# Eight buffers in place of four for the scaled rows of an expert loop

## Chip, core and metric

The kernel runs on one core of a Trainium2 chip. The metric is the time on the device in microseconds (us), the median of several runs. The engines are named as in the profile: PE (TensorE), DVE (VectorE), ACT (ScalarE), POOL (GpSimd) and SP (SyncE, which here only starts transfers).

## What is computed

One decoder layer over 64 sequences of 64 tokens of width 128: self-attention and layer norm, a gated cross-attention and layer norm, and a feed-forward part of one shared and eight routed experts, with a last layer norm. All in float32. The change touches the feed-forward part:

```python
def _expert(x, w_up, w_down):
    h = jax.nn.gelu(jnp.einsum('bsh,hf->bsf', x, w_up), approximate=False)
    return jnp.einsum('bsf,fh->bsh', h, w_down)
...
probs = jax.nn.softmax(jnp.einsum('bsh,he->bse', x, router_w), axis=-1)
top_k_prob, top_k_idx = jax.lax.top_k(probs, K)          # K = 2 of 8
onehot = jax.nn.one_hot(top_k_idx, E_ROUTED, dtype=x.dtype)
gates = jnp.einsum('bsk,bske->bse', top_k_prob, onehot)
for e in range(E_ROUTED):
    y = _expert(x, routed_up[e], routed_down[e])
    routed_out = routed_out + gates[..., e:e + 1] * y
return shared_out + routed_out + x                        # then the layer norm
```

## The kernel before

Each of the 4096 tokens goes to its two experts only. While the cross-attention and the shared expert run, POOL scatters every token's row (128 numbers, the gate, and the number of the row where the result belongs) into the table `slots` in HBM, one region for each expert: 64 indirect transfers of 128 rows (`scatter`, L554). Some of these are left when the expert loop begins and are issued inside it. DVE works out, from the counts of tokens of each expert, which tile of 128 rows belongs to which expert and where it lies.

The expert loop then goes over 71 tiles of 128 rows: 24 pairs of tiles with one expert each (tiles 0 to 47), and 23 tiles that go alone (48 to 70). For a pair `p`:

- SP loads its two tiles from `slots` into two of the 16 row buffers `xr` (L384). From the ninth pair on a row buffer is used again, and SP first waits for the scatters that read it (L388, `sc_y`).
- PE transposes the tiles (L1483), ACT and DVE split the result and the weights into a high and a low part (L991 and L987 on ACT, L2095 and L2091 on DVE), PE multiplies by the up-weights in three passes (L1493 to L1495), ACT applies the gelu (L996), and PE multiplies by the down-weights into `bank[6]` and `bank[7]` (L1506, 16 matmuls a pair, 8 for each tile), one step of the pipeline later each. The single tiles use L1464 and L1474 in their place.
- DVE scales each tile by its gates from PSUM into one of four buffers `yr` in SBUF (`y_out`, L2085). It waits for `y_ps`, the count of finished down-projections, and, from tile 4 on, for `sc_y[t % 4]`, the landing of the scatter that read the buffer last.
- POOL waits for `y_ok` and scatters the 128 scaled rows into the table `routed` in HBM (`rows_out`, L658). Its landing adds 16 to `sc_y[t % 4]`. Between the scatters of the first tiles POOL issues the routing scatters that are left (L554), one after every second tile.

PE writes `bank[6]` or `bank[7]` again only when the scaling of the tile before in that bank is done (`y_ok`). The order on every engine is written out by hand; an engine takes its instructions one after another, so that a wait holds everything behind it on that engine. On DVE a step of a pair is: `rows_low` (L2095), in steps 2 to 9 a part of the tables for the single tiles, `y_out` of the first tile, `w_low` (L2091), `y_out` of the second tile.

At two places SP waits for all `sc_y` counters before it loads the results back from `routed` for the sum of a token's two experts (L425): once for the first 56 tiles, and once for all 71. The sums, the last layer norm and the store (L434) follow.

DVE counts its own steps with `Steps`: an instruction adds one to a semaphore and the next waits for it. There are three such counters there: `vsteps` at the start, `bsteps` in the cross-attention, `rsteps` in the routing.

Of the kernel before, what the change touches and what calls it, by code (L numbers as in the profile page):

```python
# [13 lines left out]
B, S, D = 64, 64, 128  # L14
# [11 lines left out]
SLOT_TILES = FILL_TILES - 1  # L26
# [6 lines left out]
FIRST_LATE = 2 * MATES + E  # L33
BY_ACT = FIRST_LATE + 2
BY_DVE_SUMS = EG - 2
NP = 8
IN_B = 21
IN_LOOP = IN_B + 32
ROW = D + 2
GATE, DEST = D, D + 1  # L40
# [24 lines left out]
def pause(eng, sem, value, passed):  # L65

    eng.wait_ge(sem, value)
    eng.sem_inc(passed, 1)
# [7 lines left out]
def decoder_layer(nc, x, ctx_in, w_qk, w_v, w_out, b_out, conv, w_ig, b_ig, w_fg, b_fg, ln_w,  # L76
# [3 lines left out]
    def sb(name, shape, dt=F32):  # L80
        return es.enter_context(nc.sbuf_tensor(name, shape, dt))

    def sem(name):
        return es.enter_context(nc.semaphore(name))

    pair = es.enter_context(nc.psum_tensor("pair", [P, 2, 512], F32))
    bank = [pair[:, n, :] for n in range(2)]
# [71 lines left out]
    qblk = [sb(f"qblk{n}", [P, 2 * GT, NH, S]) for n in range(2)]  # L159
# [13 lines left out]
    rh = [sb(f"rh{n}", [P, 2, NH, S]) for n in range(2)]  # L173
# [62 lines left out]
    shT = [qblk[a][:, :, :, :].rearrange("p n h s -> p (n h s)").rearrange("p (c w) -> p c w", w=W) for a in range(2)]  # L236
    NX = 2 * NP
    xr = [zbuf[:, n * ROW:(n + 1) * ROW] for n in range(NX)]
    yr = [rh[0][:, :, :, :].rearrange("p a h s -> p (a h s)")[:, n * D:(n + 1) * D] for n in range(4)]
    xrT = cT[0][:, 0:2 * P].rearrange("p (a d) -> p a d", a=2)  # L240
    wst = [a[:, :, :].rearrange("p a b -> p (a b)") for a in (decay, cmat)]
    wst_hi, wst_lo = ([w[:, 4 * q:4 * q + 4, :].rearrange("p a b -> p (a b)") for q in range(2)] for w in (wq_hi, wq_lo))
# [13 lines left out]
    res_ok stat_ok mv_ok lnv_ok rstd_ok x1_ok asteps cs_ok x1T_ps x1T_ok cT_ps cT_ok g_ps  # L256
    vc_ps nrm_ok nsq_ok fabs_ok fexp_ok flog_ok igsteps rh_ok mrow_ok emx_ok floor_ok qblk_ok
    vals_ok vald_ok dd_ps decay_ok c_ok u_ps h_ok hsq_ok hva_ok hn_ok hln_ok hrs_ok res1_ok mv1_ok
    rstd1_ok x2_ok bsteps x2T_ps lg_ps lg_ok lmax_ok lexp_ok tokb_ok lnd_ok fl_ps hlw_ok
    tk_ok x2e_ok shift_ok rsteps hotb_ok rank_ps cum_ok slot_ok cnt_ok toff_ok iota_ok  # L260
    pre_ok mask_ok shu_ps sh_ok shd_ps shk_ps base_ok xr_ps xrT_ok up_ps wst_ok hT_ok y_ps y_ok passed_pool
    passed_dve keys_ok passed_pe mv2_ok rstd2_ok fina_ok find_ok tot_ps stored st_out early_ok wsa_ok""".split()
    s = {n: sem(n) for n in names}
    ld_xr = [sem(f"ld_xr{n}") for n in range(NP)]
    sc_y = [sem(f"sc_y{n}") for n in range(4)]
    ld_y = [sem(f"ld_y{n}") for n in range(EG)]
    scat = [sem(f"scat{n}") for n in range(NR)]
    al_ok = [sem(f"al_ok{k}") for k in range(GT)]
# [42 lines left out]
    def _(sp):  # L311
# [69 lines left out]
        def load_pair(p, m):  # L381
            row = sp.value_load(toffi[0:1, bass.ds(p, 1)], min_val=0, max_val=E * REG - 2 * P)
            both = zbuf[:, 2 * m * ROW:(2 * m + 2) * ROW].rearrange("p (a r) -> p a r", a=2)
            sp.dma_start(both, slots[bass.ds(row, 2 * P), :].rearrange("(a p) r -> p a r", p=P)).then_inc(ld_xr[m], 16)  # L384

        def pair_again(i, m):
            for n in (2 * m, 2 * m + 1):
                sp.wait_ge(sc_y[n % 4], 16 * (4 * i - 3 + n // 4))  # L388
            load_pair(i * NP + m, m)

        def pair_loop(lo, hi):
            with sp.Fori(lo, hi) as i:
                for m in range(NP):
                    pair_again(i, m)

        def load_alone(t):
            n = t % NX
            sp.wait_ge(sc_y[n % 4], 16 * ((t - NX) // 4 + 1))
            row = sp.value_load(toffi[0:1, t - MATES:t - MATES + 1], min_val=0, max_val=E * REG + (SLOT_TILES - 1) * P)
            sp.dma_start(xr[n][:, :], slots[bass.ds(row, P), :]).then_inc(ld_xr[n // 2], 16)  # L400

        sp.wait_ge(s["toff_ok"], 1)
        for b in range(NR // 2):
            sp.wait_ge(scat[b], 16 * 2 * RT)
        for m in range(NP):
            load_pair(m, m)
# [5 lines left out]
        sp.wait_ge(scat[NR - 2], 16 * 2 * RT)  # L412
        pair_loop(PAIRS[0] // NP, PAIRS[1] // NP)
        sp.wait_ge(s["toff_ok"], 3)
# [4 lines left out]
        for t in range(2 * MATES, SLOT_TILES):  # L419
            load_alone(t)  # L420
# [7 lines left out]
        def result_out(g):  # L428
            r = slice(g * GT, g * GT + GT)
            if A_TILES[g] > 0:  # L430
                sp.wait_ge(s["fina_ok"], a_done(g))
            if A_TILES[g] < GT:
                sp.wait_ge(s["find_ok"], d_done(g))
            sp.dma_start(out_tok[:, r, :], fin[:, r, :]).then_inc(s["stored"], 16)  # L434
        for n in range(4):
            sp.wait_ge(sc_y[n], 16 * len(range(n, FIRST_LATE, 4)))
        sp.wait_ge(s["base_ok"], NG)
        for g in range(EG):
            if g >= 3:
# [1 line left out]
            sums_in(g, y0e, fin)  # L441
        for g in (2, 0):
            result_out(g)
        for n in range(4):
            sp.wait_ge(sc_y[n], 16 * len(range(n, SLOT_TILES, 4)))
        for g in range(EG, NG):
            sums_in(g, y0, y1)
        for g in (3, 1, 5, 4, 6, 7):
# [5 lines left out]
    def _(pool):  # L454
        st = Steps(pool, s["const_p"])
# [67 lines left out]
        for q in range(2):  # L523
            for k in range(GT):
                r = slice(k * HR, k * HR + 2 * NH)
# [5 lines left out]
        def weighted(g):  # L531
            pool.wait_ge(s["h_ok"], 2 * g + 2)
            if g > 0:
                pool.wait_ge(s["res1_ok"], g)
            pool.tensor_tensor(hlw[:, :, :].rearrange("p (k h) d -> p k (h d)", k=GT),
                               hst[g % 2][:, :, :].rearrange("p (k h) d -> p k (h d)", k=GT),
                               lnw[:, :].unsqueeze(1).broadcast_to([P, GT, D]), ALU.mult).then_inc(s["hlw_ok"], 1)
# [72 lines left out]
        def in_shared(g):  # L610
            first = IN_B + 2 + 4 * (g - 1)
            pool.wait_ge(s["shu_ps"], FC * g + 2)
            scatter(first)
            pool.wait_ge(s["shu_ps"], FC * g + FC)
            scatter(first + 1)
            pool.wait_ge(s["shk_ps"], 3 * (g - 1) + 2)
            scatter(first + 2)
            pool.wait_ge(s["shd_ps"], g)
            scatter(first + 3)
# [15 lines left out]
        weighted(NG - 1)  # L635
        first = IN_B
        pool.wait_ge(s["shu_ps"], FC + 2)
# [18 lines left out]
        def rows_out(t, n):  # L656
            pause(pool, s["y_ok"], t + 1, s["passed_pool"])
            pool.indirect_dma_start(routed, bass.IndirectOffsetOnAxis(ap=xr[n][:, :].bitcast(I32)[:, DEST:DEST + 1], axis=0),  # L658
                                    yr[n % 4][:, :], None).then_inc(sc_y[n % 4], 16)
        for t in range(2 * NX):  # L660
            rows_out(t, t % NX)
            if t % 2 == 0 and IN_LOOP + t // 2 < 2 * NT:
# [918 lines left out]
    def _(dve):  # L1581
        tt, tsc, stt = dve.tensor_tensor, dve.tensor_scalar, dve.scalar_tensor_tensor
# [3 lines left out]
        st = Steps(dve, s["vsteps"])  # L1586
# [156 lines left out]


        dve.wait_ge(s["const_p"], N_CONST)
        bst = Steps(dve, s["bsteps"])
        def score(g, k):
            t = GT * g + k
            dve.wait_ge(s["decay_ok"], t + 1)
# [48 lines left out]
        def x2_out(g):  # L1798
            layernorm(g, s["mv1_ok"], s["rstd1_ok"], res, tok[:, g * GT:g * GT + GT, :], s["x2_ok"])

        r = Steps(dve, s["rsteps"])
        full = [P, RT, E]
        first_expert = io_e[:, :].unsqueeze(1).broadcast_to(full)

# [273 lines left out]
                pause(dve, s["up_ps"], t - 1, s["passed_dve"])  # L2078
            dve.tensor_copy(wst[n % 2], wup[:, bass.ds(e * FF, FF)]).then_inc(s["wst_ok"], 1)

        def y_out(t, n, times):
            dve.wait_ge(s["y_ps"], t + 1)
            if not (isinstance(t, int) and t < 4):
                dve.wait_ge(sc_y[n % 4], 16 * times)
            tsc(yr[n % 4][:, :], bank[6 + n % 2][:, 0:D], xr[n % NX][:, GATE:GATE + 1], None,  # L2085
                ALU.mult).then_inc(s["y_ok"], 1)

        def w_low(p, q):
# [8 lines left out]
        def pair_step(p, m, i):  # L2097
            known = isinstance(p, int)
            rows_low(p, m % 2)
            if known and 2 <= p < 10:  # L2100
                alone_part(p - 2)
            if not known or p >= 2:
                t, n = 2 * p - 4, 2 * m - 4
                y_out(t, n, t // 4 if known else 4 * i + n // 4)
            if not known or p >= 1 and p + 1 < MATES:
                w_low(p + 1, (m + 1) % 2)
            if known and p + 1 == MATES:
                w_out(2 * MATES, 0)
            if not known or p >= 2:
                y_out(t + 1, n + 1, (t + 1) // 4 if known else 4 * i + (n + 1) // 4)  # L2110
        dve.wait_ge(s["ld_wup"], 16)
        w_low(0, 0)
        rows_low(0, 0)
# [6 lines left out]
            pair_step(p, p % NP, p // NP)  # L2120
        first = 2 * MATES
        x_out(first, first)
        y_out(first - 4, first - 4, (first - 4) // 4)
        w_out(first + 1, first + 1)
        y_out(first - 3, first - 3, (first - 3) // 4)
        x_out(first + 1, first + 1)
        y_out(first - 2, first - 2, (first - 2) // 4)
        y_out(first - 1, first - 1, (first - 1) // 4)

        def early_add(q):  # L2130
            if q % 2 == 0:
# [22 lines left out]
        for t in range(first + 2, SLOT_TILES):  # L2154
            if t < BY_ACT:
                w_out(t, t)
            x_out(t, t)
            q = t - first_sum
            if 0 <= q < 2 * BY_DVE_SUMS:
                early_add(q)  # L2160
            if 0 <= q - 1 < 2 * BY_DVE_SUMS:
                early_mean(q - 1)
            y_out(t - 2, t - 2, (t - 2) // 4)
            if 0 <= q < 2 * BY_DVE_SUMS:
                early_total(q)
                early_stats(q)
        early_mean(2 * BY_DVE_SUMS - 1)
        y_out(SLOT_TILES - 2, SLOT_TILES - 2, (SLOT_TILES - 2) // 4)
        y_out(SLOT_TILES - 1, SLOT_TILES - 1, (SLOT_TILES - 1) // 4)

        def statistics(g):
            dve.wait_ge(s["tot_ps"], g - BY_DVE_SUMS + 1 if g < EG else 2 + 2 * (g - EG) + 2)
# [54 lines left out]
```

## Time and profile before

| | us |
|---|---|
| median of 3 runs | 445.69 |
| lowest and highest | 444.54 to 446.45 |
| span of the profiled execution | 470.2 |
| PE, DVE, ACT, POOL busy in it | 437.5, 315.0, 295.0, 189.0 |
| expert loop in it, from the first scaling to the last | 305.9 to 451.7 |

The profile is one execution. For it there is the span from its first to its last instruction, and no time of its own beside it; its span is 24.5 us over the median of the runs. Start times below are us from the start of the span. Durations of matmuls are modelled, and a row "x16" merges 16 instructions that follow one another. "Idle before, releaser" says for how long an engine had nothing to do before an instruction and what ended it; "issue" is time in which it waited for nothing that the profile shows, and "remote" is a release that the profile can't put down to an instruction or a transfer.

### The profile page before, as it was taken

To read this page: it belongs to the slowest core of one execution; us is meant where nothing else is said; L and a number is where in the kernel's file an instruction comes from. 1 tells how busy PE (TensorE), PEld (TensorE's weight loads), DVE (VectorE), ACT (ScalarE), POOL (GpSimd) and SP (SyncE) were. 2 spreads that over 40 slices of the span, in tenths; PEclk is the share of its full clock that TensorE was granted. 3 is DMA by queue.
4 is the path that set the end of the run, shared out by engine and by line. 5 is a ranking of instruction groups with operands and counts; after the bars stand their busy time and mean duration, and the time that the engine had idled before them with its cause. 6 is when DMAs were issued, how large, how long until landed. Compare 5 with 4: busy or idle time off the path is not lost.

```text
span 470.2 us, 14331 instructions
## 1 busy us (share of the span) xinstructions
PE 437.5 (93%) x5094; PEld 375.8 (80%) x5095; DVE 315.0 (67%) x999; ACT 295.0 (63%) x649; POOL 189.0 (40%) x220
## 2 busy tenths in 40 slices
PE   8999999999998999999989999989778999899994
PEld 7688888888877667766658999978767998799963
DVE  5678888888888789887864787455434434343974
ACT  5678777867675989877648853444344554136654
POOL 5622022016200122227575655456656555545430
PEclk9999999999999999979798999998999999989999
DMA  4352324900000052111121252112212222224536
GB/s 124 93 148 57 101 54 114 238 25 2 3 25 1 26 185 89 47 44 46 58 64 58 64 130 70 52 45 77 70 56 72 76 68 75 77 58 158 194 100 197
DMA packets 47774, 38.11 MB, mean 81 GB/s; under 512 B 5104, under 2 KB 40944, under 8 KB 47712
## 3 DMA queue, kind: packets, MB, share of 16 engines
q1 hardware_dynamic: 42672, 27.64, 21.5%
q0 software_dynamic: 4320, 8.92, 5.6%
q8 instruction: 40, 0.66, 0.6%
q10 hardware_dynamic: 720, 0.72, 0.5%
q14 instruction: 22, 0.18, 0.1%
HBM read 19.30 MB, written 16.34 MB: 76 GB/s over the span
## 4 chain that ended last, share of the span: by engine, by line
PE 66%; DVE 15%; ACT 6%; issue 6%; another core or an unknown queue 5%; DVEq 1%; DMA 1%; ACTq 0%
PE bank L1419 6%; PE bank L1506 6%; PE bank L1464 5%; PE bank L1474 5%; PE bank L1292 3%; PE bank L1314 3%; PE bank L1295 3%; DVE negmax L1650 2%; DVE prob L1647 2%; PE bank L1132 2%; PE bank L1079 2%; PE bank L1122 2%; PE bank L1081 2%; PE bank L1080 2%
## 5 line engine op out<-in xcount | busy, mean ns | idle before, releaser
L658 POOL DMA_INDIRECT routed<-rh,zbuf x71 | 71.7, 1010 | 66.1 <-DVE rh L2085 41.3
L2085 DVE TENSOR_SCALAR rh<-bank,zbuf 128x128 f32<-128x128 f32 x71 | 24.7, 348 | 55.9 <-remote 23.9
L1506 PE MATMUL bank<-wdn,prob 128*128 x384 | 50.9, 283 | 9.6 <-DVE rh L2085 7.7
L1506 PEld LDWEIGHTS bank<-wdn,prob 128*128 128x128 f32 x384 | 46.4, 194 | 12.7 <-issue 9.0
L996 ACT ACTIVATE prob<-bank 128x512 f32<-128x512 f32 x48 | 27.6, 597 | 33.1 <-PE bank L1495 15.9
L554 POOL DMA_INDIRECT slots<-zbuf,slot x32 | 31.4, 982 | 23.7 <-PE bank L1419 9.1
L554 POOL DMA_INDIRECT slots<-tkr,slot x32 | 31.5, 984 | 14.9 <-issue 7.2
L1493 PE MATMUL bank<-xT_hi,wq_hi 128*128 128x256 f32 x96 | 30.0, 313 | 1.5 <-issue 1.0
L981 ACT ACTIVATE prob<-bank 128x512 f32<-128x512 f32 x23 | 13.6, 597 | 27.1 <-PE bank L1464 26.4
L1419 PEld LDWEIGHTS bank<-sdn,qblk 128*128 128x128 f32 x256 | 29.7, 192 | 0.5
L1419 PE MATMUL bank<-sdn,qblk 128*128 128x128 f32 x256 | 29.9, 275 | 0.0
L691 ACT ACTIVATE prob<-prob 128x512 f32<-128x512 f32 x32 | 20.2, 631 | 14.9 <-DVE prob L1651 14.8
L1495 PE MATMUL bank<-xT_lo,wq_hi 128*128 128x256 f32 x96 | 28.0, 292 | 0.4 <-issue 0.4
L2091 DVE TENSOR_TENSOR wq_lo<-wup,wq_hi 128x512 fp32r<-128x512 f32 x24 | 16.6, 693 | 17.5 <-ACT wq_hi L987 10.5
L1494 PE MATMUL bank<-xT_hi,wq_lo 128*128 128x256 f32 x96 | 27.8, 290 | 0.3 <-issue 0.3
L1079 PE MATMUL bank<-xT_hi,wq_hi 128*128 128x512 f32 x64 | 27.9, 435 | 0.0
L1474 PE MATMUL bank<-wdn,prob 128*128 x184 | 25.4, 282 | 2.3 <-ACT prob L981 2.1
L1314 PEld LDWEIGHTS bank<-vals,cmat 64*64 64x64 f32 x512 | 18.1, 139 | 9.9 <-issue 9.9
L1474 PEld LDWEIGHTS bank<-wdn,prob 128*128 128x128 f32 x184 | 23.2, 198 | 2.6 <-issue 2.6
L1081 PE MATMUL bank<-xT_lo,wq_hi 128*128 128x512 f32 x64 | 25.2, 394 | 0.0
L1080 PE MATMUL bank<-xT_hi,wq_lo 128*128 128x512 f32 x64 | 25.0, 390 | 0.0
L1651 DVE TENSOR_TENSOR prob<-prob,negmax 128x512 f32<-128x512 f32 x32 | 23.3, 729 | 1.1
(348 smaller groups left out, 1202.9 us busy)
## 6 DMA issues: line engine op xcount, KB each, us to landing
slots<-x2T SPq DMA_DIRECT2D x8, 585.0 KB, 5.4
zbuf<-slots SPq DMA_DIRECT2D x24, 130.0 KB
tkr<-in_x SPq DMA_DIRECT2D x8, 256.0 KB, 2.9
cs<-in_ctx SPq DMA_DIRECT2D x8, 256.0 KB, 2.8
wup<-in_L_ffn_routed_up SPq DMA_DIRECT2D x1, 2048.0 KB, 9.4
zbuf<-tkr SPq DMA_DIRECT2D x8, 256.0 KB
out_x<-x2T SPq DMA_DIRECT2D x8, 256.0 KB
tkr<-routed SPq DMA_DIRECT2D x6, 256.0 KB
```

The lines of the kernel that those rows point to most:

```text
L554: pool.indirect_dma_start(slots, bass.IndirectOffsetOnAxis(ap=slot[:, k, t:t + 1], axis=0), (tkr, tk1)[k][:, t, :], None).then_inc(scat[g ...
L658: pool.indirect_dma_start(routed, bass.IndirectOffsetOnAxis(ap=xr[n][:, :].bitcast(I32)[:, DEST:DEST + 1], axis=0), yr[n % 4][:, :], None) ...
L1079: mm(bank[4 + h % 2][:, :], wq_hi[:, h, :], xh[:, :], start=True, stop=False)
L1080: mm(bank[4 + h % 2][:, :], wq_lo[:, h, :], xh[:, :], start=False, stop=False)
L1081: mm(bank[4 + h % 2][:, :], wq_hi[:, h, :], xl[:, :], start=False, stop=True).then_inc(s["z_ps"], 1)
L1314: m = mm(bank[5 + k // 2][r, c:c + 33], cmat[r, k % 2, h * S:(h + 1) * S], vals[q][r, k, h, :], start=True, stop=True)
L1419: m = mm(bank[4 + g % 2][:, k * D:(k + 1) * D], shT[g % 2][:, c, k * P:(k + 1) * P], sdn[:, c, :], start=(c == 0), stop=(c == FC - 1))
L1474: m = mm(bank[6 + n % 2][:, 0:D], hT[:, n % 2, c * P:(c + 1) * P], wdn[:, bass.ds(e * (FC * D) + c * D, D)], start=(c == 0), stop=(c == FC ...
L1493: mm(u, wst_hi[q][:, k], xp_hi[q], start=True, stop=False)
L1494: mm(u, wst_lo[q][:, k], xp_hi[q], start=False, stop=False)
L1495: m = mm(u, wst_hi[q][:, k], xp_lo[q], start=False, stop=True)
L1506: m = mm(bank[6 + a][:, 0:D], hTp[:, q, c // 2, c % 2, a, :], wdn[:, bass.ds(e * (FC * D) + c * D, D)], start=(c == 0), stop=(c == FC - 1))
```

## The change

The scaled rows get eight buffers of 128 columns in `qblk[0]`, which the loop does not use otherwise, in place of four in `rh[0]`. Each has a semaphore for its landing, so there are eight `sc_y` in place of four; the waits of DVE, SP and POOL count by eight. To make room among the semaphores, `bsteps` and `rsteps` go, and their steps are counted on `vsteps`.

```diff
+NY = 8
...
-    yr = [rh[0][:, :, :, :].rearrange("p a h s -> p (a h s)")[:, n * D:(n + 1) * D] for n in range(4)]
+    yr = [qblk[0][:, :, :, :].rearrange("p n h s -> p (n h s)")[:, n * D:(n + 1) * D] for n in range(NY)]
...
-    sc_y = [sem(f"sc_y{n}") for n in range(4)]
+    sc_y = [sem(f"sc_y{n}") for n in range(NY)]
...
         def pair_again(i, m):
             for n in (2 * m, 2 * m + 1):
-                sp.wait_ge(sc_y[n % 4], 16 * (4 * i - 3 + n // 4))
+                sp.wait_ge(sc_y[n % NY], 16 * (2 * i - 1 + n // NY))
             load_pair(i * NP + m, m)
...
             n = t % NX
-            sp.wait_ge(sc_y[n % 4], 16 * ((t - NX) // 4 + 1))
+            sp.wait_ge(sc_y[n % NY], 16 * ((t - NX) // NY + 1))
...
-        for n in range(4):
-            sp.wait_ge(sc_y[n], 16 * len(range(n, FIRST_LATE, 4)))
+        for n in range(NY):
+            sp.wait_ge(sc_y[n], 16 * len(range(n, FIRST_LATE, NY)))
...
-        for n in range(4):
-            sp.wait_ge(sc_y[n], 16 * len(range(n, SLOT_TILES, 4)))
+        for n in range(NY):
+            sp.wait_ge(sc_y[n], 16 * len(range(n, SLOT_TILES, NY)))
...
             pool.indirect_dma_start(routed, bass.IndirectOffsetOnAxis(ap=xr[n][:, :].bitcast(I32)[:, DEST:DEST + 1], axis=0),
-                                    yr[n % 4][:, :], None).then_inc(sc_y[n % 4], 16)
+                                    yr[n % NY][:, :], None).then_inc(sc_y[n % NY], 16)
...
-        bst = Steps(dve, s["bsteps"])
+        bst = r = st
...
-        r = Steps(dve, s["rsteps"])
...
-        def y_out(t, n, times):
+        def y_out(t, n):
             dve.wait_ge(s["y_ps"], t + 1)
-            if not (isinstance(t, int) and t < 4):
-                dve.wait_ge(sc_y[n % 4], 16 * times)
-            tsc(yr[n % 4][:, :], bank[6 + n % 2][:, 0:D], xr[n % NX][:, GATE:GATE + 1], None,
+            if t >= NY:
+                dve.wait_ge(sc_y[n % NY], 16 * (t // NY))
+            tsc(yr[n % NY][:, :], bank[6 + n % 2][:, 0:D], xr[n % NX][:, GATE:GATE + 1], None,
                 ALU.mult).then_inc(s["y_ok"], 1)
```

The calls of `y_out` lose their third argument; nothing else changes.

## Rows read from the trace of the kernel before

**Rows 1.** The page: span, busy times, chain that ended last.
```profile
span 470.2 us, 14331 instructions
...
PE 437.5 (93%) x5094; PEld 375.8 (80%) x5095; DVE 315.0 (67%) x999; ACT 295.0 (63%) x649; POOL 189.0 (40%) x220
...
PE 66%; DVE 15%; ACT 6%; issue 6%; another core or an unknown queue 5%; DVEq 1%; DMA 1%; ACTq 0%
```
**Rows 2.** Stages: length, busy PE, weight loads, DVE, ACT, POOL; clock, DMA share, GB/s.
```profile
303.00:364.00 61.00, 50.39 (x387) 47.32 (x386) 28.01 (x78) 26.91 (x53) 35.66 (x35) 0.96 0.21 60
364.00:406.00 42.00, 40.88 (x343) 40.12 (x342) 17.40 (x46) 19.86 (x38) 23.25 (x24) 0.98 0.27 75
```
**Rows 3.** Timeline of PE, the down-projections of four pairs: start, length, line.
```profile
303.78 1.95 PE L1506 MATMUL bank<-wdn,prob 128*128 x16
307.21 1.95 PE L1506 MATMUL bank<-wdn,prob 128*128 x16
...
366.40 1.95 PE L1506 MATMUL bank<-wdn,prob 128*128 x16
369.83 1.95 PE L1506 MATMUL bank<-wdn,prob 128*128 x16
```
**Rows 4.** Line L1506 from 303 to 366: count, ns min/median/max, first and last start.
```profile
L1506 PE MATMUL bank<-wdn,prob x208: 273/275/422, 303.8 to 363.4; 128*128 x104
```
**Rows 5.** Line L2085 in the whole span: the wait that the profile can't name.
```profile
  remote: 23.9, 7
```
**Rows 6.** Timeline of DVE from 305 to 318.
```profile
305.87 0.35 DVE L2085 TENSOR_SCALAR rh<-bank,zbuf 128x128 f32<-128x128 f32 x1
306.72 0.69 DVE L2091 TENSOR_TENSOR wq_lo<-wup,wq_hi 128x512 fp32r<-128x512 f32 x1 [0.51 <-issue]
307.33 0.35 DVE L2085 TENSOR_SCALAR rh<-bank,zbuf 128x128 f32<-128x128 f32 x1
...
315.91 0.35 DVE L2085 TENSOR_SCALAR rh<-bank,zbuf 128x128 f32<-128x128 f32 x1 [4.06 <-remote]
```
**Rows 7.** Timeline of POOL from 306 to 314: the indirect transfers.
```profile
307.03 1.22 POOL L658 DMA_INDIRECT routed<-rh,zbuf  x1 [4.92 <-DVE rh L2085]
308.55 0.96 POOL L554 DMA_INDIRECT slots<-zbuf,slot  x1 [0.31 <-issue]
309.82 0.96 POOL L658 DMA_INDIRECT routed<-rh,zbuf  x1 [0.30 <-issue]
...
313.61 0.95 POOL L658 DMA_INDIRECT routed<-rh,zbuf  x1 [0.30 <-issue]
```
**Rows 8.** Line L388, SP's waits for scatters before a pair is loaded again.
```profile
L388 SPq EVENT_SEMAPHORE  x16: 17/17/17, 312.1 to 379.7; - x16
```
**Rows 9.** Timeline of SP: the second load behind such waits.
```profile
316.63 0.38 SPq L384 DMA_DIRECT2D zbuf<-slots  x1
```
**Rows 10.** Timeline of POOL near 400: the scatter of tile 43.
```profile
399.64 0.96 POOL L658 DMA_INDIRECT routed<-rh,zbuf  x1 [0.30 <-issue]
```
**Rows 11.** Timeline of DVE near 404: the scaling of tile 47.
```profile
404.17 0.35 DVE L2085 TENSOR_SCALAR rh<-bank,zbuf 128x128 f32<-128x128 f32 x1 [0.54 <-issue]
```
**Rows 12.** Waits from 303 to 366: us in total, times, longest.
```profile
ACT xT_hi L991 <- remote: 7.7, 3, 4.7
...
ACT prob L996 <- remote: 5.3, 3, 2.6
```
**Rows 13.** Lines L658 and L554 from 306 to 358: counts, ns min/median/max.
```profile
L658 POOL DMA_INDIRECT routed<-rh,zbuf x21: 952/958/1439, 307.0 to 355.5; - x21
...
L554 POOL DMA_INDIRECT slots<-zbuf,slot x6: 958/959/959, 308.6 to 356.7; - x6
L554 POOL DMA_INDIRECT slots<-tkr,slot x5: 958/958/959, 312.3 to 352.8; - x5
```
**Rows 14.** Timeline from 451 to 458: the last scatter and the load behind it.
```profile
452.86 0.96 POOL L658 DMA_INDIRECT routed<-rh,zbuf  x1 [0.35 <-issue]
...
456.07 0.34 SPq L425 DMA_DIRECT2D wup<-routed  x1
```

More of the change, by code:

```diff
@@ L258, in decoder_layer @@
     vals_ok vald_ok dd_ps decay_ok c_ok u_ps h_ok hsq_ok hva_ok hn_ok hln_ok hrs_ok res1_ok mv1_ok
-    rstd1_ok x2_ok bsteps x2T_ps lg_ps lg_ok lmax_ok lexp_ok tokb_ok lnd_ok fl_ps hlw_ok
-    tk_ok x2e_ok shift_ok rsteps hotb_ok rank_ps cum_ok slot_ok cnt_ok toff_ok iota_ok
+    rstd1_ok x2_ok x2T_ps lg_ps lg_ok lmax_ok lexp_ok tokb_ok lnd_ok fl_ps hlw_ok
+    tk_ok x2e_ok shift_ok hotb_ok rank_ps cum_ok slot_ok cnt_ok toff_ok iota_ok
     pre_ok mask_ok shu_ps sh_ok shd_ps shk_ps base_ok xr_ps xrT_ok up_ps wst_ok hT_ok y_ps y_ok passed_pool
@@ L2103, in pair_step @@
                 t, n = 2 * p - 4, 2 * m - 4
-                y_out(t, n, t // 4 if known else 4 * i + n // 4)
+                y_out(t, n)
             if not known or p >= 1 and p + 1 < MATES:
@@ L2109, in pair_step @@
             if not known or p >= 2:
-                y_out(t + 1, n + 1, (t + 1) // 4 if known else 4 * i + (n + 1) // 4)
+                y_out(t + 1, n + 1)
         dve.wait_ge(s["ld_wup"], 16)
@@ L2122, in _ @@
         x_out(first, first)
-        y_out(first - 4, first - 4, (first - 4) // 4)
+        y_out(first - 4, first - 4)
         w_out(first + 1, first + 1)
-        y_out(first - 3, first - 3, (first - 3) // 4)
+        y_out(first - 3, first - 3)
         x_out(first + 1, first + 1)
-        y_out(first - 2, first - 2, (first - 2) // 4)
-        y_out(first - 1, first - 1, (first - 1) // 4)
+        y_out(first - 2, first - 2)
+        y_out(first - 1, first - 1)
         def early_add(q):
@@ L2162, in _ @@
                 early_mean(q - 1)
-            y_out(t - 2, t - 2, (t - 2) // 4)
+            y_out(t - 2, t - 2)
             if 0 <= q < 2 * BY_DVE_SUMS:
@@ L2167, in _ @@
         early_mean(2 * BY_DVE_SUMS - 1)
-        y_out(SLOT_TILES - 2, SLOT_TILES - 2, (SLOT_TILES - 2) // 4)
-        y_out(SLOT_TILES - 1, SLOT_TILES - 1, (SLOT_TILES - 1) // 4)
+        y_out(SLOT_TILES - 2, SLOT_TILES - 2)
+        y_out(SLOT_TILES - 1, SLOT_TILES - 1)
         def statistics(g):
```

## The prediction

> **What bounds the kernel now.** I read the page first: the span, the busy shares, the chain; then the stages, the waits of the expert loop, and in order of time the four engines that pass a tile on. The page [rows 1] shows TensorE (PE) busy for 93% of a span of 470.2 us. Of the chain that ended last 66% is PE, 15% VectorE (DVE), and 5%, 23.5 us, is put down to "another core or an unknown queue". On one core that is a release that the profile can't name.
>
> The stages [rows 2] tell where it lies. From 303 to 364 us, the first half of the pairs, PE is busy for 50.39 of 61 us; in the rest of the pairs for 40.88 of 42. The pairs show it at a finer grain: the first down-projections start at 303.78 and 307.21, 3.43 us apart, and so do those at 366.40 and 369.83 [rows 3]. Between 303.78 and 366.40 lie 208/16 = 13 pairs [rows 4], 4.82 us each: 13 x 1.39 = 18.1 us lost.
>
> The line that the change touches stands beside the loss. L2085 scales a tile's rows into one of four buffers; it waits for the tile's down-projection (`y_ps`) and for the landing of the row scatter that last read the buffer (`sc_y`). In the whole span the engine sat idle before it for 23.9 us, 7 times, until "remote" [rows 5]. One would take these for scatters still in flight. Two things in the trace speak against it.
>
> First, the times. Tile 4 is scaled at 315.91 after 4.06 us of "remote" [rows 6]; it needs the buffer of tile 0, whose scatter POOL issued at 307.03 [rows 7]. SyncE (SP) waits on the same counters before it loads a pair again. Its first such wait, for tiles 0 and 1, was over at 312.1 [rows 8]. So the buffers of tiles 4 and 5 were free 3.8 us before tile 4 was scaled. The scatter of tile 1 was issued at 309.82 [rows 7], so a landing takes at most 2.3 us by that wait. The load of the next pair left at 316.63 [rows 9], 3.02 us after tile 3's scatter was issued at 313.61, with SP's own reading of an offset in it. I use 3.0 us as the upper bound. Over all tiles from 4 on, the closest that the scaling of a tile comes to the issue of the scatter four tiles before is 4.53 us: tile 43's at 399.64 [rows 10], tile 47's scaling at 404.17 [rows 11]. 4.53 is more than 3.0: by this trace the wait on `sc_y` is never the one that ends last.
>
> Second, others wait alike. In the same stretch ScalarE (ACT) waits for "remote" 7.7 us before L991 and 5.3 before L996 [rows 12]. In the code these wait only for PE's counters (`xr_ps`, `up_ps`) and touch no scatter buffer. So what is late in the "remote" gaps is PE's word to the other engines. It happens while POOL issues without pause: 308.55 to 313.61, five issues 1.26 us apart, of which the first two and the last are shown [rows 7]. Why PE's word is late there, the trace does not say.
>
> The timed runs have a median of 445.69 us, 24.5 below the span. This one profiled execution holds a loss that the timed runs do not, or hold in a smaller part; that the "remote" gaps (23.9 us) are most of it is my supposition, from their size alone.
>
> **The change part by part.** *Four more buffers.* Removed in effect: the wait of L2085 for the scatter four tiles back, replaced by one for eight back; for tiles 4 to 7 it is gone. Instructions: 71 scalings and 71 scatters before and after, each of the same shape. By the profiled execution the gain is 0, since no such wait ended last; the sum is 470.2 - 0 = 470.2.
>
> In a run without the gaps POOL is closer to the limit, and this has to be bounded. POOL needs for two tiles and the routing scatter between them 313.61 - 309.82 = 3.79 us [rows 7], PE gives two tiles in 3.43 [rows 3]: POOL falls back by 0.36 us a pair, as long as routing scatters are left. These are 6 + 5 = 11 in the loop [rows 13], one a pair: 0.36 x 11 = 4.0 us at most. What four buffers forgive: a buffer comes back after two pairs, 6.87 us; the second tile of a pair is scaled at 307.33 [rows 6], issued at 309.82, so 2.48 us, and lands 2.3 to 3.0 later: 1.4 to 2.1 us are left over. The scaling would so be late by 4.0 - 2.1 = 1.9 to 4.0 - 1.4 = 2.6 us by the last of the 11. PE itself forgives 0.4: the scaling ends at 307.68, and PE writes that bank again at about 308.1, half way through the 16 matmuls that start at 307.21. So 1.5 to 2.2 us of PE's time, if nothing else makes room; below, 0, as the profile has it. After the 11th, POOL needs 2.53 us a pair against 3.43 and catches up, but PE is then the bound and what it lost stays lost. I take 0.5 us, near the end that a trace shows.
>
> The first tiles of the loop are no cost: the new buffers lie on half of `qblk[0]`, which the shared expert's last matmuls read before PE's first down-projection, so the first scaling finds them free without a wait.
>
> *Eight counters instead of four.* SP waits for all of them at two places, eight waits more in all. A wait that finds its counter there takes 17 ns [rows 8]: 0.14 us, and hidden: both places wait for a last scatter anyway. At the end POOL issues the scatter of tile 70 at 452.86, and SP sends its first load of the sums at 456.07 [rows 14]. The last to land is counter 2 of 4, then 6 of 8; behind it stands one counter in either case. So 0 on the path. If that cover were gone it would be 0.14 us.
>
> *Step counters.* Two counters of DVE are merged with the one of its start. Every step still adds one and waits for itself, in the same order on one engine; the instructions are as many. 0 us, and no cover needed.
>
> **The rivals.** *1, faster: the "remote" waits are scatters after all.* For it: the name, and that they end about when POOL's run of issues ends. Against: the two points above. If so, and if the timed runs hold them, eight buffers give back most of 23.5 us on the chain: about 422 to 427.
>
> *2, faster: POOL is later in timed runs than this trace shows, and four buffers run out.* For: 3.79 against 3.43. Against: one longest issue of 1.439 us among 952 to 958 ns [rows 13]. The case in rows: if each issue were held for the 0.69 us of the VectorE subtraction beside it [rows 6], a pair would take POOL 3.79 + 3 x 0.69 = 5.86, and the buffers would run out within a pair. Four more hold two pairs more, so they can save two pairs of PE at most, 6.9 us: 438.8 to 443.5.
> The Trainium skill speaks for this rival (SBUF — State Buffer, the box on the "DVE blocks DMA" trap): descriptors of a transfer issued from POOL aren't written while VectorE holds the port that they share. By that rule the 6.9 us would be there to win; by the median of 958 ns it is the 0 to 2.2 above, and the trace does not bear the rule out here.
>
> *3, slower: longer runs of POOL.* PE's word is late while POOL issues without pause. If four buffers cut such a run short in timed runs and eight don't, a longer run brings one or two more gaps. Price: 23.9/7 = 3.4 us each, 449.1 to 452.5. It decides if a run grows past the five or six issues after which the gaps now come. Against: in this trace the buffers never cut a run; PE's lateness does.
>
> **How the numbers follow.** Forecast: nothing that can be measured, 445.69 - 0.5 = 445.2, its own range 443.5 to 446.4, chance 0.72. Rival 1: 0.04. Rival 2: 0.16. Rival 3: 0.08. This kernel's measurement can tell about 0.5%, 2.2 us. Rival 1 and most of rival 2 lie below that: faster 0.17. Rival 3: slower 0.08. Same: 0.75. The range goes from 442.5, which leaves out rival 1 and the deep half of rival 2, to 448.0, which leaves out rival 3: about 0.2 outside.
>
> **What would show it.** Right, if in the changed kernel's trace L2085 still has "remote" waits of the size of before, ACT has them too, the pairs from 366 us on still come every 3.43 us, and the counts of L2085, the scatters and the step instructions are the same. Rival 1: L2085's "remote" is gone and the first half of the pairs comes at about 3.5 us each. Rival 2: POOL's issues go on without pause where L2085 paused before, and the time falls with no change of ACT's waits. Rival 3: more than 7 gaps, in runs of over six issues. Wrong would be any change over 2.2 us with the same waits as before.

## The result and the profile after

The changed kernel takes 446.1 us (median of 13 runs, 444.12 to 449.38), the kernel before 444.84 (13 runs beside them, 443.2 to 446.45). The medians lie 1.3 us apart; the ratio, which is worked out from all the runs and not from the two medians, is 1.0037, 95% interval 1.0019 to 1.0054. By it the kernel is 1.6 us slower, where 0.5 us faster was forecast. The time lies inside the range and inside the 0.5% that I had called no change, but the sign is the other one, and a mechanism stands behind it.

First the page of the changed kernel: span, busy times, granted clock in 40 slices of 11.1 us, and the chain that ended last. The time of this execution is 447.83 us, among the longest of the 13.

```profile
span 445.8 us, 14333 instructions
...
PE 423.8 (95%) x5094; PEld 367.5 (82%) x5095; DVE 315.6 (71%) x999; ACT 297.9 (67%) x649; POOL 191.0 (43%) x220
...
PEclk9999999999999999999969999999999899999998
...
PE 63%; DVE 18%; ACT 8%; issue 5%; DMA 4%; DVEq 1%; SPq 1%; POOL 0%; ACTq 0%; POOLq 0%
```

Against [rows 1] the span is 24.4 us shorter and the "unknown queue" has left the chain. That is not the change: the kernel before, profiled once more (the first experiment), has a span of 443.9 us and no "remote" gaps either, and no profile after it has any. The gaps of [rows 5] and [rows 12] belonged to one execution, and all comparisons from here on are made with the second profile of before. The line of the scaling, L2085, in the whole span, first of the changed kernel, then of before (idle time before it, times, by what ended it).

```profile
L2085 DVE TENSOR_SCALAR qblk<-bank,zbuf x71: 339/350/352, 300.9 to 427.1; 128x128 f32<-128x128 f32 x71
...
  PE bank L1507: 24.4, 21
  PE bank L1475: 12.1, 16
```
```profile
L2085 DVE TENSOR_SCALAR rh<-bank,zbuf x71: 342/350/352, 302.2 to 425.5; 128x128 f32<-128x128 f32 x71
...
  PE bank L1506: 14.4, 13
  PE bank L1474: 12.1, 16
  DMA routed<-rh,zbuf: 10.5, 12
```

So in this execution of the kernel before the four buffers do run out: twelve scalings wait 10.5 us in all for the landing of a scatter. The change removes every one of these waits, just as its diff says, and the kernel is not faster. Where PE (TensorE) now waits is seen in its timeline around the 17th pair, pair 16 (start, length, line, idle before and what ended it). Before:

```profile
340.12 1.16 PE L1506 MATMUL bank<-wdn,prob 128*128 x8 [0.53 <-DVE rh L2085]
...
346.20 2.02 PE L1506 MATMUL bank<-wdn,prob 128*128 x16
348.67 0.43 PE L1483 MATMUL pair<-ident,zbuf 128*128 128x128 f32 x2 [0.44 <-DMA zbuf<-slots]
```

And after:

```profile
340.06 1.95 PE L1507 MATMUL bank<-wdn,prob 128*128 x16
...
343.50 1.95 PE L1507 MATMUL bank<-wdn,prob 128*128 x16
348.62 0.43 PE L1484 MATMUL pair<-ident,zbuf 128*128 128x128 f32 x2 [3.17 <-DMA zbuf<-slots]
...
350.74 3.28 PE L1507 MATMUL bank<-wdn,prob 128*128 x16
353.86 0.38 PE L1484 MATMUL pair<-ident,zbuf 128*128 128x128 f32 x2
...
355.52 1.95 PE L1507 MATMUL bank<-wdn,prob 128*128 x16
```

PE runs up to pair 16 without a stop, and then stands idle for 3.17 us until the rows of pair 16 have landed. The next sixteen down-projections take 3.28 us in place of 1.95. The stages tell why (start and end, length, busy PE, weight loads, DVE, ACT, POOL, granted clock, DMA share, GB/s). After, then before:

```profile
340.00:350.00 10.00, 6.83 (x59) 6.52 (x59) 3.37 (x9) 4.01 (x9) 7.56 (x9) 1.00 0.27 78
350.00:354.00 4.00, 4.00 (x25) 4.00 (x23) 0.80 (x2) 1.78 (x3) 2.86 (x4) 0.57 0.40 105
354.00:392.00 38.00, 38.00 (x337) 38.00 (x336) 17.73 (x49) 19.03 (x34) 23.56 (x23) 1.00 0.31 85
```
```profile
340.00:350.00 10.00, 9.43 (x78) 9.12 (x79) 5.35 (x14) 4.81 (x10) 7.56 (x9) 1.00 0.27 80
350.00:354.00 4.00, 4.00 (x37) 4.00 (x37) 1.74 (x5) 2.76 (x5) 3.09 (x4) 1.00 0.46 111
```

Behind the idle stretch the granted clock is 0.57 in the mean of 4 us, mostly the lower level of 1.2 GHz; in the kernel before it stays at 1.00 (2.4 GHz) there.

Why do pair 16's rows come so late? SP (SyncE) may load it only when all routing scatters have landed, since those fill the table that it reads. That wait is its own line, `sp.wait_ge(scat[NR - 1], ...)`, ahead of the second half of the pairs. The line of SP in the changed kernel, from 338.4 us for 6.972 us, and POOL's last routing scatter (L555) with the issues around it:

```profile
L417 SPq EVENT_SEMAPHORE  x1: 6972/6972/6972, 338.4 to 338.4; - x1
```
```profile
338.94 1.30 POOL L555 DMA_INDIRECT slots<-tkr,slot  x1 [0.31 <-issue]
340.55 0.95 POOL L659 DMA_INDIRECT routed<-qblk,zbuf  x1 [0.30 <-issue]
341.81 0.96 POOL L659 DMA_INDIRECT routed<-qblk,zbuf  x1 [0.31 <-DVE qblk L2085]
343.07 0.96 POOL L555 DMA_INDIRECT slots<-zbuf,slot  x1 [0.30 <-DVE qblk L2085]
```

The 11th routing scatter is issued at 343.07, SP's wait is over at 338.4 + 7.0 = 345.4, and PE starts pair 16 at 348.62. POOL had issued without pause since 302.1. So POOL's queue, not a buffer, sets when pair 16 begins.

To compare kernels whose loops begin at different times I count from the first down-projection of each (start times from the timelines, us):

| kernel | 11th routing scatter issued | transposes of pair 16 | from there to pair 23 | last scaling |
|---|---|---|---|---|
| before, second profile | 42.91 | 48.50 | 24.25 | 125.38 |
| after | 44.20 | 49.76 | 25.85 | 128.27 |

The loop is 2.89 us longer in the changed kernel's execution: 1.26 up to pair 16 and 1.60 behind it. The theory to test (A) had so far these parts: POOL's last routing scatter holds PE at pair 16; eight buffers let PE come there earlier and wait in one piece; the one piece costs the clock behind it. Left over was why POOL's last routing scatter is itself 1.3 us later. The rivals: the merged step counters, or the buffers' place in `qblk[0]`, cost the time (B); the first profile's "remote" gaps come and go with the change (C).

### The profile page after: what moved, and what is told of

The parts are those of the page before. It is cut to its first block, busy times and chain, and to the rows that moved or that the text cites. A ratio compares the mean times of both kernels' runs of the same rounds, so it can differ in the third digit from the quotient of the medians.

```text
span 445.8 us, 14333 instructions
## 1 busy us (share of the span) xinstructions
PE 423.8 (95%) x5094; PEld 367.5 (82%) x5095; DVE 315.6 (71%) x999; ACT 297.9 (67%) x649; POOL 191.0 (43%) x220
## 4 chain that ended last, share of the span: by engine, by line
PE 63%; DVE 18%; ACT 8%; issue 5%; DMA 4%; DVEq 1%; SPq 1%; POOL 0%; ACTq 0%; POOLq 0%
PE bank L1507 9%; PE bank L1420 6%; PE bank L1465 5%; PE bank L1475 4%; PE bank L1494 3%; PE bank L1496 2%; PE bank L1495 2%; DVE negmax L1651 2%; DVE prob L1648 2%; PE bank L1133 2%; PE bank L1080 2%; PE bank L1123 2%; PE bank L1082 2%; PE bank L1081 2%; DVE tkr L1642 2%
## 5 line engine op out<-in xcount | busy, mean ns | idle before, releaser
L659 POOL DMA_INDIRECT routed<-qblk,zbuf x71 | 71.4, 1006 | 46.1 <-DVE qblk L2085 30.6
L2085 DVE TENSOR_SCALAR qblk<-bank,zbuf 128x128 f32<-128x128 f32 x71 | 24.8, 349 | 36.9 <-PE bank L1507 24.4
L1507 PE MATMUL bank<-wdn,prob 128*128 x384 | 48.1, 280 | 0.0
L1507 PEld LDWEIGHTS bank<-wdn,prob 128*128 128x128 f32 x384 | 46.5, 197 | 0.0
L555 POOL DMA_INDIRECT slots<-zbuf,slot x32 | 33.1, 1034 | 19.5 <-PE bank L1420 5.6
L997 ACT ACTIVATE prob<-bank 128x512 f32<-128x512 f32 x48 | 28.6, 598 | 14.9 <-PE bank L1496 12.3
L555 POOL DMA_INDIRECT slots<-tkr,slot x32 | 32.1, 1004 | 12.7 <-issue 5.2
L982 ACT ACTIVATE prob<-bank 128x512 f32<-128x512 f32 x23 | 13.7, 597 | 22.7 <-PE bank L1465 22.7
L2091 DVE TENSOR_TENSOR wq_lo<-wup,wq_hi 128x512 fp32r<-128x512 f32 x24 | 16.7, 696 | 16.1 <-ACT wq_hi L988 14.0
L1475 PE MATMUL bank<-wdn,prob 128*128 x184 | 24.5, 276 | 0.1
L464 POOL TENSOR_TENSOR xT_lo<-x1T,xT_hi 128x512 fp32r<-128x512 f32 x4 | 5.2, 1297 | 44.9 <-ACT xT_hi L679 44.9
```

The source lines that it names most:

```text
L555: pool.indirect_dma_start(slots, bass.IndirectOffsetOnAxis(ap=slot[:, k, t:t + 1], axis=0), (tkr, tk1)[k][:, t, :], None).then_inc(scat[g ...
L997: act.activation(prob[:, 2 * q + b, :], up_bank(q, b)[:, :], ACT.Gelu).then_inc(s["hT_ok"], 1)
L1475: m = mm(bank[6 + n % 2][:, 0:D], hT[:, n % 2, c * P:(c + 1) * P], wdn[:, bass.ds(e * (FC * D) + c * D, D)], start=(c == 0), stop=(c == FC ...
L1507: m = mm(bank[6 + a][:, 0:D], hTp[:, q, c // 2, c % 2, a, :], wdn[:, bass.ds(e * (FC * D) + c * D, D)], start=(c == 0), stop=(c == FC - 1))
```

## The experiments

**The kernel before once more.** No edit.

> The kernel before, unchanged, for a second profile. Theory A (one idle stretch): PE's wait for the pair-16 load is set by POOL, which issues its last routing scatter at the same place in both kernels; four buffers make PE lose the time in small pieces ahead of it (VectorE's scalings late by up to 2 us for tiles 17 to 25, PE waiting for them), eight gather it in one stretch of 3.17 us, and then the granted clock falls to half for 3.4 us, which costs some 1.7 us. So here no single PE wait over 2 us stands before the transposes of pair 16, the first half of the pairs loses about 2 to 3 us in waits of down-projections for scalings, and no half clock follows pair 16. Theory B (counters or place): the same waits as in the changed kernel, 3 us before pair 16, and half clock behind it; what differs lies in VectorE's step instructions. Both: a span of about 442.8, without the remote gaps of the first profile.

Measured: 445.88 us (one run), span 443.9, the rows shown above. As theory A expected, there is no single long wait and no lower clock behind pair 16, and rival B's wait of 3 us is missing. Two of its numbers missed: PE's waits for scalings cost 1.4 us and not 2 to 3, and the 11th routing scatter does not leave at the same place in both kernels. Rival C falls: no "remote" gap in either kernel.

**One part alone: the merged counters and the new place, with four buffers.** In the changed kernel:

```diff
-NY = 8
+NY = 4
...
-                sp.wait_ge(sc_y[n % NY], 16 * (2 * i - 1 + n // NY))
+                sp.wait_ge(sc_y[n % NY], 16 * (4 * i - 3 + n // NY))
```

> The changed kernel with four buffers again: merged step counters and the new place of the rows stay. Theory A: ratio to the kernel before 1.000, within 0.002. Theory B (the merged counters or the new place cost the time): 1.0037, as the whole change.

Measured: 445.09 us against 445.15, ratio 0.9992 (0.9972 to 1.0012). The waits for scatters are back at the same size, in the new place (waits from 290 to 360 us: total, times, longest):

```profile
DVE qblk L2085 <- DMA routed<-qblk,zbuf: 11.0, 11, 2.0
```

Theory B falls. The counters and the place together cost nothing that these runs can tell; the slowdown belongs to the number of buffers.

**The idle stretch filled.** The changed kernel, with PE's loop over the pairs written as two and 13 calls of a matmul without use ahead of pair 16:

```diff
+            if lo * NP == PAIRS[1]:
+                for _ in range(13):
+                    mm(bank[0][:, 3 * P:4 * P], ident[:, :], ident[:, :], start=True, stop=True)
```

> The changed kernel; PE multiplies 13 times two constant 128 x 128 matrices into an unused part of a bank (some 2.9 us) ahead of pair 16, where it would wait for the load, and the loop over the pairs stands there twice, for 8 to 15 and 16 to 23. Theory A: no half clock behind pair 16, ratio to the kernel before 0.998 to 1.001. Theory B: 1.0037 as before, or more by the filler. A third, that the wait itself and not the clock is the loss: 1.0037.

Measured: 445.92 us, ratio 1.0019 (1.0000 to 1.0037), a little above the 0.998 to 1.001 expected. PE's timeline (the 13 calls show as 26 matmuls):

```profile
345.01 3.07 PE L1552 MATMUL pair<-ident 128*128 128x128 f32 x26
348.82 0.44 PE L1484 MATMUL pair<-ident,zbuf 128*128 128x128 f32 x2 [0.74 <-DMA zbuf<-slots]
350.53 1.95 PE L1507 MATMUL bank<-wdn,prob 128*128 x16
```

Pair 16 still waits for its rows, but the down-projections behind it take 1.95 us, and from pair 16 to pair 23 it is 24.09 us in place of 25.85.

**The control for it: the loop in two, no filler.** The same with `range(0)` in place of `range(13)`.

> The changed kernel with PE's loop over the pairs written as two, and no filler: the control for the filler of matmuls. Theory A: as the changed kernel, ratio 1.002 to 1.005, with one idle stretch of 2.5 to 3.3 us of PE before pair 16 and half the clock for some 3.4 us behind it. Rival: the split of the loop itself took the half clock away; then the clock stays up behind pair 16 and the ratio is 1.002 or less.

Measured: 447.14 us, ratio 1.0054 (1.0030 to 1.0077); idle stretch and ratio are a little over what was expected. Its timeline and its stages:

```profile
348.05 0.69 PE L1484 MATMUL pair<-ident,zbuf 128*128 128x128 f32 x2 [3.79 <-DMA zbuf<-slots]
```
```profile
340.00:350.00 10.00, 6.21 (x47) 6.02 (x46) 3.33 (x8) 2.94 (x6) 7.56 (x9) 0.90 0.31 86
350.00:354.00 4.00, 4.00 (x32) 4.00 (x31) 1.17 (x3) 2.21 (x4) 2.32 (x3) 0.83 0.49 118
```

The lower clock is here too (0.90 and 0.83), behind an idle stretch of 3.79 us; 25.55 us from pair 16 to pair 23. So the split is not what kept the clock up; the filler is. It is worth 25.55 - 24.09 = 1.46 us in the traces, and 1.0054 - 1.0019 = 0.35%, 1.6 us, in the times. The two intervals of the times still overlap, so that the traces show the cost of the clock and the times only agree with it. The split has a price of its own: pair 16 starts 0.6 us later than in the changed kernel (50.38 against 49.76), though the 11th routing scatter leaves at the same time. So the filler's kernel is to be compared with the control and not with the changed kernel.

**POOL's routing scatters earlier.** The changed kernel with the 11 routing scatters issued after tiles 0, 2, 4, 6, 8, 10, 12, 13, 14, 15 and 16, in place of every second tile up to 20:

```diff
+        left = list(range(IN_LOOP, 2 * NT))
         for t in range(2 * NX):
             rows_out(t, t % NX)
-            if t % 2 == 0 and IN_LOOP + t // 2 < 2 * NT:
-                scatter(IN_LOOP + t // 2)
+            if left and (t % 2 == 0 or t >= 12):
+                scatter(left.pop(0))
```

> The changed kernel; POOL issues the 11 routing scatters that are left after tiles 0, 2, 4, 6, 8, 10, 12, 13, 14, 15 and 16 in place of every second tile up to 20: four issues of 1.26 us, 5.0 us, earlier. Theory A: the load of pair 16 lands about 2 us before PE wants it, no wait of 3.17 us and no half clock, 4 to 5 us less than the changed kernel: ratio to the kernel before 0.991 to 0.995. Theory B: the wait is gone as well, but the counters' cost stays: 0.995 to 0.998. If scattered rows are now late for the loads of pairs 12 to 15, the gain is smaller by PE's waits there.

Measured: 442.27 us, ratio 0.9943 (0.9914 to 0.9971). The 11th routing scatter leaves 38.83 us after the first down-projection, 5.4 us earlier, and pair 16 starts at 46.42 with no idle time ahead of it:

```profile
344.54 1.95 PE L1508 MATMUL bank<-wdn,prob 128*128 x16
346.33 0.38 PE L1485 MATMUL pair<-ident,zbuf 128*128 128x128 f32 x2
347.98 1.95 PE L1508 MATMUL bank<-wdn,prob 128*128 x16
```

This kernel is faster than both.

**The same order with four buffers.** The same edit in the kernel before.

> The kernel before, four buffers, with the routing scatters issued earlier (after tiles 0, 2, 4, 6, 8, 10, 12, 13, 14, 15 and 16). Theory A (POOL's last routing scatter holds PE at pair 16, and eight buffers are worth something only once that is out of the way): POOL is behind PE by 6 x 0.36 = 2.2 us at tile 12, and by 2.5 x (5.06 - 3.43) = 4.1 us more at tile 17; four buffers forgive about 2, so PE loses some 4 us there in pieces before line L1506, and gains the 1.2 us of before; time 1.003 to 1.007 of before. Rival B (only the time of the last routing scatter counts, the buffers do not): as with eight buffers, 0.992 to 0.996, and no wait of PE for a scaling over 0.6 us.

Measured: 448.0 us, ratio 1.0055 (1.0028 to 1.0081). The order that brings the kernel with eight buffers 0.57% below before puts the one with four 0.55% above it, although the 11th routing scatter leaves early here too (38.07 us after the first down-projection). Now PE waits for scalings, in the stretch in which POOL has two issues a tile (timeline of PE, then the wait's total in the loop):

```profile
341.75 1.15 PE L1507 MATMUL bank<-wdn,prob 128*128 x8 [2.50 <-DVE rh L2086]
```
```profile
DVE rh L2086 <- DMA routed<-rh,zbuf: 10.7, 8, 4.5
...
PE bank L1507 <- DVE rh L2086: 3.6, 3, 2.5
```

Transposes of pair 16: 53.10 us after the first down-projection, 6.7 later than with eight. Of these, 3.6 us are PE's waits for scalings; part of the rest is the clock, which falls here too, behind the wait of 2.50 us (same columns as the stages above):

```profile
341.00:349.00 8.00, 7.02 (x45) 6.83 (x46) 3.71 (x9) 2.21 (x4) 5.33 (x6) 0.79 0.30 88
```

So the buffers themselves work; what they give depends on what waits next.

**Why POOL is later: VectorE's subtraction made thin.** In the timelines of the changed kernel POOL's issues of 1.2 to 1.44 us, in place of 0.96, stand where the subtraction `w_low` (L2091) is running as the issue starts. First two such lines beside POOL's at 338.94 and 341.81 above:

```profile
338.71 0.69 DVE L2091 TENSOR_TENSOR wq_lo<-wup,wq_hi 128x512 fp32r<-128x512 f32 x1 [0.64 <-ACT wq_hi L988]
...
342.02 0.69 DVE L2091 TENSOR_TENSOR wq_lo<-wup,wq_hi 128x512 fp32r<-128x512 f32 x1 [0.51 <-ACT wq_hi L988]
```

The first begins 0.23 us before the issue at 338.94, which takes 1.30; the second 0.21 after the issue at 341.81, which takes 0.96. The four long ones between the loop's first issue and the 11th routing scatter are longer by 1.55 us in all (0.26, 0.47, 0.48 and 0.34). The kernel before has two there, of 1.03 and 1.15 us, 0.26 in all, over whose start other instructions of VectorE run (L1937 and L1945, of one partition). 1.55 - 0.26 = 1.29 us is just what separates the 11th routing scatters (44.20 and 42.91), since POOL does not pause in either kernel. To test it, `w_low` is cut from 512 to 32 columns, in both kernels; what is left out is the low part of the pairs' up-weights in the other 480 columns.

```diff
-            tt(wst_lo[q], wup[:, bass.ds(e * FF, FF)], wst_hi[q], ALU.subtract).then_inc(s["wst_ok"], 2)
+            tt(wst_lo[q][:, 0:P // 4], wup[:, bass.ds(e * FF, P // 4)], wst_hi[q][:, 0:P // 4], ALU.subtract).then_inc(s["wst_ok"], 2)
```

> The changed kernel with VectorE's subtraction w_low cut from 512 to 32 columns: the low part of the weights of the pairs is left out but for these columns. Theory A (POOL's issues of 1.2 to 1.44 us are those over whose start w_low runs): they are gone, all issues from the second on are about 0.96 us; the last routing scatter is issued 42.8 to 43.2 us after the first down-projection in place of 44.20; PE's idle before pair 16 shrinks from 3.17 to about 1.9 us. Time 0.3 to 1.5 us below the changed kernel, ratio 0.999 to 1.003; if the clock does not fall behind a shorter idle, up to 1.6 us less. Rival (the long issues come from the transfers themselves, the rows or the queue): four or five issues over 1.2 us remain, and the last routing scatter stays at 44.2.

> The kernel before with the same cut of w_low to 32 columns: the low part of the weights of the pairs is left out but for these columns. Theory A: with four buffers VectorE waits for landings and w_low seldom falls on the start of an issue, so there is little to win: the last routing scatter moves by 0.3 us or less from 42.91 us after the first down-projection, time within 0.3 percent of before. Rival (w_low costs elsewhere, as by delaying the second scaling of each pair): PE's small waits before L1506 shrink and the time falls by 0.5 to 1 us.

Measured: changed kernel 442.97 us, ratio 0.9963 (0.9939 to 0.9987); kernel before 443.61, ratio 0.9965 (0.9941 to 0.9989). POOL's scatters of rows and routing scatters in the first 45 us of the loop, changed kernel with the whole subtraction and with the thin one (ns min/median/max):

```profile
L659 POOL DMA_INDIRECT routed<-qblk,zbuf x23: 954/958/1443, 302.1 to 345.6; - x23
...
L555 POOL DMA_INDIRECT slots<-tkr,slot x5: 954/961/1301, 307.4 to 338.9; - x5
```
```profile
L659 POOL DMA_INDIRECT routed<-qblk,zbuf x26: 954/959/1099, 300.3 to 345.9; - x26
...
L555 POOL DMA_INDIRECT slots<-tkr,slot x5: 956/959/962, 305.4 to 335.8; - x5
```

The long issues are gone but for one of 1.10 us, over whose start L1945 runs, and with them the difference between the kernels: the 11th routing scatter leaves 42.08 us after the first down-projection with eight buffers (44.20 with the whole subtraction) and 42.12 with four (42.91). Pair 16 starts at 47.63 and 47.66. My expectation for eight buffers was too careful by 0.7 us, and that for four missed: 0.79 us in place of at most 0.3, because the first issue of the loop is hit in both kernels, starts 0.48 us earlier without the subtraction, and I had not counted it. The rival of that expectation is half right: PE's waits for scalings do shrink, from 0.77 to 0.41 us; but pair 16 starts 0.84 us earlier, by as much as the scatter does. PE's idle stretch in the changed kernel shrinks to 1.05 us, and the clock behind it stays up:

```profile
345.17 0.43 PE L1484 MATMUL pair<-ident,zbuf 128*128 128x128 f32 x2 [1.05 <-DMA zbuf<-slots]
347.03 1.95 PE L1507 MATMUL bank<-wdn,prob 128*128 x16
```

The eight buffers are then worth 0.9963/0.9965: nothing, with intervals of 0.24% on each side.

The table of all profiles, as above; each ratio is to the kernel before in the runs beside it:

| kernel | 11th routing scatter | pair 16 | pair 16 to 23 | last scaling | ratio |
|---|---|---|---|---|---|
| before | 42.91 | 48.50 | 24.25 | 125.38 | 1 |
| after | 44.20 | 49.76 | 25.85 | 128.27 | 1.0037 |
| four buffers, rest of the change | 43.24 | 49.02 | 24.24 | 125.89 | 0.9992 |
| after, filler | 44.22 | 50.23 | 24.09 | 126.94 | 1.0019 |
| after, split alone | 44.21 | 50.38 | 25.55 | 128.46 | 1.0054 |
| after, routing early | 38.83 | 46.42 | 24.03 | 123.08 | 0.9943 |
| before, routing early | 38.07 | 53.10 | 24.03 | 129.79 | 1.0055 |
| after, thin subtraction | 42.08 | 47.63 | 24.24 | 124.50 | 0.9963 |
| before, thin subtraction | 42.12 | 47.66 | 24.24 | 124.53 | 0.9965 |

## Why the prediction was wrong, point by point

**The bound.** Right: the timed runs don't have the "remote" gaps, so rival 1's 20 us were not there to win. That the gaps are no scatters is not shown: they came back in no later profile, with four buffers or eight, and the claim rests on the prediction's two points. Wrong: "by this trace the wait on `sc_y` is never the one that ends last". That held for the one execution with the gaps; the second has 12 such waits and 10.5 us, as the paragraph on a run without the gaps had bounded it.

**The size of what four buffers cost.** Nearly right: 1.5 to 2.2 us of PE's time, worked out from POOL's 3.79 us a pair against PE's 3.43. In the second profile of before, the two pair steps with a wait for a scaling take 4.04 and 4.23 us in place of 3.43, 1.4 us in all, just below that range. That is the term that I cut to 0.5 because the trace at hand showed none.

**The step that failed** is the one behind it: that this time, once removed, would be PE's to keep ("PE is then the bound and what it lost stays lost"), with nothing that waits next. What waits next is pair 16, behind SP's load, behind the landing of POOL's 11th routing scatter. I counted these 11 scatters as a load on POOL and didn't ask who waits for the last of them. No buffer of scaled rows makes POOL faster, so the 2.1 us that before loses up to pair 16 (48.50 against the 46.42 of the kernel without any wait; 1.4 of them before scalings, the rest on pair 16's load) come back there, as 3.3 us (49.76 - 46.42). The experiments with early routing show it from both sides: with that wait out of the way eight buffers against four are worth 1.0055/0.9943 = 1.0113, some 5 us, the lower clock of the one with four among them; with it in the way, nothing or less.

**Slower and not the same** it became by two things that the prediction didn't have. POOL's last routing scatter leaves 1.3 us later, since VectorE, freed from waiting for landings, drifts against POOL's issues and hits their starts: five of them after the first, lengthened by 0.26 to 0.48 us, four of these before the 11th routing scatter. The thin subtraction takes the difference away, so it is shown that the collisions make POOL late. Why four buffers have fewer is read from the timelines alone: there the scalings wait for landings, which keeps VectorE in step with POOL. Six `w_low` between 329 and 349 us in the second profile of before start 0.67 to 0.68 us after an issue's start, have 0.09 to 0.11 us left when the next one starts, and lengthen none. One of them and the issue that it runs into:

```profile
337.43 0.69 DVE L2091 TENSOR_TENSOR wq_lo<-wup,wq_hi 128x512 fp32r<-128x512 f32 x1 [0.52 <-issue]
```
```profile
338.03 0.96 POOL L658 DMA_INDIRECT routed<-rh,zbuf  x1 [0.31 <-issue]
```

The step is not kept everywhere: with four buffers and the rest of the change two issues ahead of that stretch are hit, 1.07 and 1.41 us long, and the 11th routing scatter leaves 0.33 us later (43.24) than in before. The second thing is the clock: the idle stretch of 3.17 us makes the way from pair 16 to pair 23 1.6 us longer than before's shorter ones do; the filler and its control show in their traces that this is the clock.

**Rival 2** had half of this. It is the sentence with which I set it aside, that the trace doesn't bear the rule out, that is wrong. The rule of the Trainium skill (SBUF — State Buffer, the box on the "DVE blocks DMA" trap) is that descriptors of POOL's transfers are not written while VectorE, in an operation of a two-port mode, holds the shared port. These traces show a delay of that kind for a subtraction of two tensors in SBUF: six issues in the first 45 us of the loop are lengthened by what is left of the subtraction less some 0.12 us, and none by it once it is thin. I read the median of [rows 13], 958 ns, where the maximum of 1439 ns was the row to ask about. But the rival had the sign the wrong way round: up to pair 16 the eight buffers do not absorb the collisions, they bring them about. The rule speaks of the port; that it is the port, and not another thing that both engines use, no run here tells apart.

**Rival 3** ended on the side that the measurement took, but the mechanism is another: there were no gaps for longer runs of POOL to bring.

**Counters, eight waits of SP, the new place: 0.** Right, by the kernel with four buffers and the rest of the change. The end that answers to [rows 14] is as long as before: last scatter at 428.28, first load of the sums at 431.44, 3.16 us against 3.21.

```profile
428.28 0.95 POOL L659 DMA_INDIRECT routed<-qblk,zbuf  x1 [0.30 <-issue]
```
```profile
431.44 0.34 SPq L426 DMA_DIRECT2D wup<-routed  x1
```

**What stays open.** The traces differ by 2.9 us in the loop, the timed runs by 1.6 (0.8 to 2.4). The spans differ by 1.9 alone, as the changed kernel's loop begins 1.3 us earlier; over the profiles with no "remote" gaps the first down-projection starts between 297.5 and 300.2 us, and the cause of that spread was not looked for. The profiled execution of the changed kernel had a granted clock of 0.985, the shortest of its 13 runs (444.12 us) one of 0.998; that some runs escape the lower clock at pair 16 would explain it, but only one of the 13 was profiled.

## What to carry to other kernels

Before buffers are added to take away a wait, follow the engine that is late, here POOL, to the last thing that it issues and ask who waits for that: if the faster engine meets it again a little later, the time only moves, and in one piece. A wait that looks like waste can also keep two engines in step; removed, they drift into each other. And a profile whose span is 5% over the timed runs is an execution of its own kind: take another, or cost the case without its gaps first.

## What the runs showed that I had not expected

An indirect issue of POOL whose start falls into a running subtraction of VectorE from SBUF to SBUF (128x512, 0.69 us) is mostly lengthened by the time for which the subtraction still runs, less some 0.12 us. In the changed kernel: 315.00, still 0.39 us to run, 1.22 in place of 0.96; 338.94, 0.46, 1.30; 345.60, 0.55, 1.39; 321.58, 0.59, 1.43; 328.36, 0.61, 1.44. Two issues there that start 0.01 us after a subtraction (311.22 and 335.16) take 0.95, and a subtraction that begins 0.04 us or more after the issue's start does it nothing in any profile.

PE's clock can turn one wait into more than the same time in pieces: behind a single idle stretch of 3.17 us the pair step took 5.24 us in place of 3.43, at a granted clock of 0.57 for 4 us; before's pieces of 0.24, 0.53 and 0.44 us were followed by a clock of 1.00, and so was the single 1.05 us with the thin subtraction. Matmuls without use in the stretch kept it at 1.00.
